# Reordered products and copies in four stages of a four-layer transformer kernel, and a second LayerNorm that turns centred rows

### What does this kernel compute?

```python
# layer 0: self attention, cross attention, MLP
x = x + gate_sa * self_attention(ln(x) * (1 + scale_sa) + shift_sa)
q = ln(x) @ q_w + q_b                      # the second LayerNorm: no scale, no shift
k, v = split(context @ kv_w + kv_b)        # 77 keys
x = x + softmax(mask(q k^T * SCALE)) v @ ca_proj_w + ca_proj_b
x = x + gate_ff * (gelu((ln(x) * (1 + scale_ff) + shift_ff) @ fc1_w + fc1_b) @ fc2_w + fc2_b)
# layer 1: attention in windows of 64, rows rolled by 32; then top-16 cross attention, SwiGLU
# layer 2: self attention with rotary positions, cross attention, tanh-GELU MLP
# layer 3: prototypes, router, experts
nx = ln(x) * gamma + beta
evidence = softmax(nx @ Wq @ (prototype_bank @ Wk)^T * H**-0.5) @ (prototype_bank @ Wv)
combined = concat([nx, evidence, anchor])
probs = softmax(combined @ router_W + router_b)                  # 3 experts
expert_out[e] = silu(combined @ e_w1[e] + e_b1[e]) @ e_w2[e] + e_b2[e]
routed = sum(expert_out[e] * probs[e])
g = sigmoid(silu(combined @ gate_w1 + gate_b1) @ gate_w2 + gate_b2)
return x + g * (routed @ out_w + out_b)
```

### Which lines change?

It does five things.

- Phase 1 (second LayerNorm): ScalarE copies the centred rows out of PSUM without a scale, TensorE turns them and spreads the inverse deviation (into bank 0), and VectorE multiplies the two straight into the input of the q projection. The products of the MLP weights and the mask products around it are put in another order, and VectorE's copies of them follow the multiplication.
- Phase 3 (window attention): ScalarE copies the output weights first and loads the table for Exp after them; TensorE's two idle products come before its waits, and the bias fold of the next phase comes behind the last values and into another bank. One idle product goes.
- Phase 8 (last MLP): its bias product is made while the LayerNorm is waited for, in the place of idle products, with the biases of router and gate.
- Phase 9 (prototypes): the products of `open_router` are no longer between the scores and the hidden products.
- Mixing at the end: the third expert is added like the second, then one product with half the gate, then the sum with x; the separate tile for the third expert's gate goes.

```diff
-        SPREAD = (None, None, 0, BQ, BQ, 0, BQ, 3, 0, 3)
+        SPREAD = (None, 0, 0, BQ, BQ, 0, BQ, 3, 0, 3)
@@ ScalarE: norm, keep_weights, scale_turned @@
-                if p == 1:
-                    act.wait_ge(rstd_done.sem, rstd_done.count(p))
-                    act.activation(XN[:, 0:P], bank(BX, X_AT, X_AT + P), ACT.Copy,
-                                   scale=rstd[:, 0:1]).then_inc(xn_ready.sem, 1)
-                else:
-                    act.activation(XN[:, :], bank(BX, X_AT, NX), ACT.Copy).then_inc(xn_ready.sem, 1)
+                act.activation(XN[:, :], bank(BX, X_AT, NX), ACT.Copy).then_inc(xn_ready.sem, 1)
...
                 if p == 3:
                     keep_out(1, 0, 0)
+                    preload(ACT.Exp, p)
...
+                if p == 1:
+                    act.wait_ge(xnT_done.sem, xnT_done.count(p))
+                    act.activation(XT[:, :], bank(BXT, XT_AT, XT_AT + P), ACT.Copy).then_inc(xt_ready.sem, 1)
+                    return
...
-                if kind == WINDOW:
-                    preload(ACT.Exp, p)
@@ TensorE: normalise @@
                 if p == 1:
                     cols(0, "ada_ff", 0, 2, 3, 400).then_inc(made["cols0_made"], 1)
                     pe.wait_ge(gates_ready[0], 2)
-                    m2_products(0, 0, BQ)
-                    m2_products(0, 2, BSET).then_inc(made["m2_0_made"], 1)
+                    m2_products(0, 0, 2)
                     turn_rows(p)
+                    m2_product(0, 2, BSET)
+                    spread(p)
+                    m2_product(0, 3, BSET).then_inc(made["m2_0_made"], 1)
+                    pe.wait_ge(kept["kv0_kept"], 2)
+                    open_scores(p, 1, 2)
...
                 if p == 8:
                     hidden_first(p)
-                    idle(1, BSET)
+                    open_router()
                     turn_rows(p)
-                    idle(1, BSET)
+                    open_logits()
                     spread(p)
-                    idle(2, BSET)
+
+                    add_bias(2, "m2")
+                    logits_part(2, False)
@@ TensorE: turned_attention @@
-                if PHASES[p] == CROSS:
-                    if p == 1:
-                        pe.wait_ge(kept["kv0_kept"], 2)
-                        pe.wait_ge(kept["cols0_kept"], 1)
-                        open_scores(p, 0, NCH)
-                        pe.wait_ge(kept["m2_0_kept"], 2)
...
                 elif p == 1:
                     out_products(0, "co", BXT, 0).then_inc(made["co0_made"], 1)
+                    open_scores(p, 0, 1)
+                    pe.wait_ge(kept["cols0_kept"], 1)
+                    open_scores(p, 3, NCH)
+                    pe.wait_ge(kept["m2_0_kept"], 1)
+                    open_scores(p, 2, 3)
...
                 if p == 1:
+                    pe.wait_ge(kept["m2_0_kept"], 2)
                     pe.wait_ge(kept["co0_kept"], 1)
@@ TensorE: window_attention @@
                 project(p)
+                idle(2, 2)
                 pe.wait_ge(kept["out1_kept"], 1)
                 pe.wait_ge(kept["fold_kept"], 1)
-                idle(2, 0)
                 scores(p)
...
-
-                pe.matmul(bank(3, 400, 400 + WIDE), w(1, "q"), shift_of(p + 1).broadcast_to([P, WIDE]), start=True,
-                          stop=True).then_inc(made["fold_made"], 1)
                 turn_over(p)
                 pe.wait_ge(pt_last_ready[1].sem, pt_last_ready[1].count(p))
                 values(p, 3, stop=True, j0=2)
+
+                pe.matmul(bank(1, 0, WIDE), w(1, "q"), shift_of(p + 1).broadcast_to([P, WIDE]), start=True,
+                          stop=True).then_inc(made["fold_made"], 1)
                 m2_product(1, 0, 2)
-                idle(1, 0)
                 add_output(p)
@@ TensorE: mlp, open_experts, open_router, proto @@
-                add_bias(l, "m2")
+                if p != 8:
+                    add_bias(l, "m2")
...
-                if step == 0:
-                    pe.matmul(bank(BQ, 0, 512), zero_b[:, :].broadcast_to([P, P]), zero_b[:, :].broadcast_to([P, 512]),
-                              start=True, stop=False, skip_group_check=True)
...
             def open_router():
-                logits_part(2, False)
+
+                pe.matmul(bank(BQ, 0, 512), zero_b[:, :].broadcast_to([P, P]), zero_b[:, :].broadcast_to([P, 512]),
+                          start=True, stop=False, skip_group_check=True)
+                pe.matmul(last_gate, vcol(3, "gate2").broadcast_to([P, P]), ident, start=False, stop=False,
+                          skip_group_check=True)
+
+            def open_logits():
                 pe.matmul(router_logits, vcol(3, "router").broadcast_to([P, P]), ident[:, 0:NE], start=False,
                           stop=False, skip_group_check=True)
-                pe.matmul(last_gate, vcol(3, "gate2").broadcast_to([P, P]), ident, start=False, stop=False,
-                          skip_group_check=True)
...
                 pe.matmul(bank(BXT, 0, NC), ZT[:, :], QK3[:, :], start=False, stop=True).then_inc(ps_done, 1)
-                open_router()
                 pe.wait_ge(h_ready.sem, h_ready.count(PROTO_AT))
@@ VectorE: modulate, keep_then, mix @@
             def modulate(p):
-                dve.wait_ge(xt_ready.sem, xt_ready.count(p) - 1)
-                dve.wait_ge(spread_done.sem, spread_done.count(p) - 1)
+                dve.wait_ge(xt_ready.sem, xt_ready.count(p))
+                dve.wait_ge(spread_done.sem, spread_done.count(p))
+                if p == 1:
+                    dve.tensor_tensor(HT[:, :], XT[:, :], spread_over(p), ALU.mult).then_inc(h_ready.sem, 1)
+                    return
...
             def keep_then(p):
+                if p == 1:
+                    keep_m2(0, 2, BSET)
+                    keep("co0", WO[0, "co"][:, :], bank(BXT, 0, NY))
...
-                for e in range(1, NE - 1):
+                for e in range(1, NE):
                     dve.wait_ge(expert_done, e + 1)
                     dve.wait_ge(mix_done, e)
                     dve.scalar_tensor_tensor(RM[:, :], expert(e), weight[e], RM[:, :], ALU.mult,
                                              ALU.add).then_inc(mix_done, 1)
                 dve.wait_ge(sigmoid_ready, 1)
-                dve.tensor_scalar(TL[:, :], TH[:, :], weight[NE - 1], 0.5, ALU.mult, ALU.mult).then_inc(sigmoid_ready, 1)
-                dve.wait_ge(mix_done, NE - 1)
-                dve.tensor_tensor(RM[:, :], RM[:, :], TH[:, :], ALU.mult).then_inc(mix_done, 1)
+                dve.wait_ge(mix_done, NE)
+                dve.scalar_tensor_tensor(RM[:, :], RM[:, :], 0.5, TH[:, :], ALU.mult, ALU.mult).then_inc(mix_done, 1)
                 dve.wait_ge(ready["x_saved"], 1)
-                dve.wait_ge(mix_done, NE)
-                dve.scalar_tensor_tensor(RM[:, :], RM[:, :], 0.5, XS[:, :], ALU.mult, ALU.add).then_inc(mix_done, 1)
-                dve.wait_ge(sigmoid_ready, 2)
-                dve.wait_ge(expert_done, NE)
-                dve.tensor_tensor(XO[:, :], expert(NE - 1), TL[:, :], ALU.mult).then_inc(mix_done, 1)
-                dve.wait_ge(mix_done, NE + 2)
-                dve.tensor_tensor(XO[:, :], XO[:, :], RM[:, :], ALU.add).then_inc(out_ready, 1)
+                dve.wait_ge(mix_done, NE + 1)
+                dve.tensor_tensor(XO[:, :], RM[:, :], XS[:, :], ALU.add).then_inc(out_ready, 1)
```

More of the change, by code:

```diff
@@ L216, in build @@
         TH = sb("TH", [P, P])
-        TL = sb("TL", [P, P])
         XO = sb("XO", [P, P])
@@ L639, in scale_turned, with modulate @@
                 act.activation(XT[:, :], bank(BXT, XT_AT, XT_AT + P), ACT.Copy, scale=scale).then_inc(xt_ready.sem, 1)
[L641 to L646, removed]
-                if p == 1:
-                    act.activation(HT[:, :], src, ACT.Copy).then_inc(h_ready.sem, 1)
-                    return
-                act.activation(HT[:, :], src, ACT.Identity, bias=AG[:, 0, 0:1],
+            def modulate():
+                act.wait_ge(kept["ada0_kept"], 1)
+                act.wait_ge(xnT_done.sem, xnT_done.count(0))
+                act.activation(HT[:, :], bank(BXT, XT_AT, XT_AT + P), ACT.Identity, bias=AG[:, 0, 0:1],
                                scale=AG[:, 0, 1:2]).then_inc(h_ready.sem, 1)
@@ L816, in _ @@
                     norm(p)
-                if p < 2:
-                    modulate(p)
+                if p == 0:
+                    modulate()
                 elif kind in NORMED:
                     scale_turned(p)
-                if kind == WINDOW:
-                    preload(ACT.Exp, p)
                 if kind == GLU:
@@ L992, in normalise @@
                     out_products(1, "co", 0, NY).then_inc(made["out1_made"], 1)
-                    pe.wait_ge(xt_ready.sem, xt_ready.count(p) - 1)
+                    pe.wait_ge(xt_ready.sem, xt_ready.count(p))
                     first_sum(bank(BK, 0, P), w(1, "qkv", P), p)
@@ L1578, in keep_first @@
                     keep_cols("cols0", 0, 4, 2, 3, "ada_ff", 400)
```

(6 more changed lines are left out.)

### What did one profiled run look like?

One profiled execution on the slowest core, in us unless ns is written; L12 is line 12 of the kernel. 1 busy time (PEld: TensorE's weight loads), 2 busy tenths in 40 slices (PEclk: granted clock), 3 DMA queues, 4 the chain that ended last, 5 costly groups with the idle time before them and its releaser, 6 DMA issues.

```text
span 107.4 us, 2377 instructions; the slowest of 8 cores (106.0 to 107.4 us)
## 1 busy us (share of the span) xinstructions
PE 96.0 (89%) x877; PEld 72.3 (67%) x882; DVE 55.1 (51%) x248; ACT 60.1 (56%) x188; POOL 24.0 (22%) x65
## 2 busy tenths in 40 slices
PE   6949999999999889989789999897998999999970
PEld 2437987688797448469568569456765677488970
DVE  6416864464053695279998525465731443204282
ACT  5613813288446492347769549572813496459650
POOL 7720202000244050200887720210002000212000
PEclk9999999999999999999999999999999999999998
DMA  3699999989100000000000000000000000000000
GB/s 73 138 209 325 348 316 323 379 290 336 80 3 3 6 0 0 0 0 0 0 0 9 3 0 0 0 0 6 0 0 0 6 0 3 0 0 0 6 0 24
DMA packets 1884, 7.75 MB, mean 72 GB/s; under 512 B 464, under 2 KB 1232, under 8 KB 1488
## 3 DMA queue, kind: packets, MB, share of 16 engines
q1 hardware_dynamic: 1728, 7.53, 22.6%
q10 hardware_dynamic: 144, 0.07, 0.2%
HBM read 7.53 MB, written 0.07 MB: 71 GB/s over the span
## 4 chain that ended last, share of the span: by engine, by line
PE 67%; ACT 10%; DVE 8%; DMA 5%; issue 5%; POOL 2%; SPq 1%; DVEq 0%; ACTq 0%
PE PS L893 7%; PE PS L1127 6%; DMA W<-in_w 5%; PE PS L1157 5%; PE PS L906 5%; PE PS L1106 4%; PE PS L1136 4%; PE PS L1166 3%; DVE MX L1634 3%; PE PS L889 3%; ACT square L594 3%; PE PS L1399 2%; PE PS L959 2%; PE PS L965 2%; PE PS L1152 2%
## 5 line engine op out<-in xcount | busy, mean ns | idle before, releaser
L457 POOL TENSOR_TENSOR rstd<-var_eps,minus_half 128x1 f32<-128x1 f32 x10 | 5.6, 556 | 49.3 <-ACT square L594 49.3
L1634 DVE TENSOR_REDUCE MX<-PS 128x4 f32<-128x512 f32 (+2 forms) x20 | 9.8, 545 | 5.4 <-PE PS L1106 4.3
L1569 DVE TENSOR_TENSOR ZT<-XT,PS 128x128 f32<-128x128 f32 x8 | 2.3, 288 | 17.9 <-PE PS L965 9.3
L889 PE MATMUL PS<-zero_b 128*128 128x512 bf16 x28 | 9.8, 448 | 1.5 <-POOL zero_b L446 0.9
L589 ACT ACT_TABLE_LOAD x8 | 10.3, 1283 | 0.1
L693 ACT ACTIVATE E<-PS,MX 128x128 f32<-128x128 f32 (+2 forms) x24 | 6.0, 341 | 7.5 <-DVE MX L1634 7.5
L1127 PE MATMUL PS<-FIRST,MX 128*128 128x128 f32 (+1 forms) x48 | 7.1, 278 | 0.6 <-DVE MX L1634 0.4
L1127 PEld LDWEIGHTS PS<-FIRST,MX 128*128 128x128 f32 (+1 forms) x48 | 5.2, 141 | 1.6 <-DVE MX L1634 1.6
L889 PEld LDWEIGHTS PS<-zero_b 128*128 128x128 bf16 x33 | 3.7, 121 | 3.9 <-issue 2.3
L1136 PE MATMUL PS<-FIRST,E 128*77 128x128 f32 (+1 forms) x34 | 5.6, 279 | 0.6 <-ACT E L693 0.2
L594 ACT ACTIVATE square<-PS 128x129 f32<-128x129 f32 x9 | 2.5, 279 | 6.4 <-PE PS L893 6.4
(11 more groups left out here) (314 smaller groups left out, 245.9 us busy)
## 6 DMA issues: line engine op xcount, KB each, us to landing
W<-in_w SPq DMA_DIRECT2D x1, 2052.5 KB, 22.9
W<-in_w SPq DMA_DIRECT2D x1, 1920.0 KB, 13.6
W<-in_w SPq DMA_DIRECT2D x1, 1600.0 KB, 18.4
W<-in_w SPq DMA_DIRECT2D x1, 768.0 KB, 9.1
W<-in_w SPq DMA_DIRECT2D x1, 320.0 KB, 6.5
W<-in_w SPq DMA_DIRECT2D x1, 192.0 KB, 5.6
W<-in_w SPq DMA_DIRECT2D x1, 128.0 KB, 3.6
TABLES<-in_tables SPq DMA_DIRECT2D x1, 128.0 KB, 14.6
```

What stands on the lines that cost most here:

```text
L457: pool.tensor_tensor(rstd[:, :], var_eps[:, :], minus_half[:, :], ALU.pow).then_inc(rstd_done.sem, 1)
L889: pe.matmul(bank(at, 0, 512), zero_b[:, :].broadcast_to([P, P]), zero_b[:, :].broadcast_to([P, 512]), start=True, stop=True)
L1634: dve.tensor_reduce(MX[:, c, :], bank(c, 0, CH * n).rearrange("p (h k) -> p h k", h=CH), AX.X, ALU.max, negate=True).then_inc(max_done.sem, 1)
```

### How long did it take before?

| what | value |
|---|---|
| device time, median of 3 (range) | 109.29 us (108.95 to 109.29) |
| profiled execution, its own time | 109.17 us |
| span of the profile, slowest core (all cores) | 107.4 us (106.0 to 107.4) |
| busy: TensorE, ScalarE, VectorE, GpSimd | 89%, 56%, 51%, 22% |
| chain that ended last: TensorE, ScalarE, VectorE | 67%, 10%, 8% |
| granted clock of the profiled core | 0.996 |
| window attention: ScalarE's table load | 33.97 to 35.25 us, 1.28 us |
| prototype phase: softmax weights ready on VectorE | 99.09 + 0.26 = 99.35 us |
| last MLP: fourth tanh-GELU ends on ScalarE | 95.03 us |
| last sum on VectorE ends | 105.13 + 0.29 = 105.42 us |

### What did the forecast say?

TensorE, busy 89% of the span with 67% of the chain, often waits or does small work first: 0.38 + 0.4 + 0.2 + 0.1 + 0.4 + 0.2 = 1.7 us, taken as 1.6, gives 107.7 us (107.1 to 108.4).

### Did it help?

The kernel now needs 1.6% less time.

The changed kernel takes 107.42 us (median of 3 runs, 107.37 to 107.43) against 109.29 us: 1.87 us less, ratio 0.9838 with a 95% interval of 0.9809 to 0.9867. The profiled execution itself took 107.42 us beside a span of 105.5 us; before it was 109.17 us beside 107.4 us.

The account below looks back on a forecast made before the run.

Parts of the forecast that it names:

- Second LayerNorm: Phase 1, squares to q projection input: 2.11 us against 1.77 us in the third LayerNorm's form, projection 0.11 us late; gain 0.38 us.
- The queue that the prediction feared: VectorE's copies of the MLP weights, now after the modulation, might lose some of the 1.7 us, so 1.6 us was taken.
- Window attention ahead of the scores: Window attention: with output weight copies before the 1.28 us table load, scores wait only for keys, starting about 0.4 us earlier.
- Fold behind the last values: Window attention: taking the bias fold from between the values gives another 0.2 us.
- Last MLP and prototypes: Bias product moves into waiting time, 0.1 us; three small products no longer precede the hidden products, softmax weights turn 0.4 us earlier.
- Mixing: Last expert's product and sum, one half-scaled product and one sum replace a longer VectorE queue, ending about 0.2 us earlier.
- The fear of a lower clock: TensorE granted 1.2 GHz for a few microseconds of a later stage, ending at about 110.2 us; chance of slower 0.03.

### Why was the prediction right, and which steps missed?

The forecast was 107.7 us, with 107.1 to 108.4 us as its range; measured were 107.42 us. The main cause of the 1.87 us is what was forecast: at places on one chain TensorE stood behind a step of another engine, or did small products ahead of urgent ones, and the change takes these out. The stretches of the timelines that it edits, the same on all 8 cores to 0.03 us, fell by 0.28 (second LayerNorm), 0.35 and 0.22 (window attention), 0.10 (last MLP), 0.35 (prototypes) and 0.07 us (mixing), 1.37 us together, where the forecast had 1.68 us. 0.22 us came from two stretches that it does not edit, and about 0.3 us of the median lie ahead of the first edited instruction, where cores differ by 1.3 us among themselves. So the closeness of the total is partly luck: the forecast terms gave 0.31 us less than forecast, and 0.5 us that it did not have made up for it. With its own terms alone the kernel would have taken about 107.9 us.

- **Second LayerNorm, forecast 0.38, measured 0.28 us.** The mechanism is right: with this part alone in the old kernel the stretch from the LayerNorm's squares to the first maximum of the scores fell from 3.99 to 3.71 us. From the inverse deviation on, the old chain was a scaled copy on ScalarE, a turn and a second copy, 1.10 us to the input of the projection; the new one is a spread on TensorE and a multiplication on VectorE, 0.78 us. The forecast took 0.34 us for this, from the third LayerNorm, and 0.04 of the 0.11 us by which the projection started late, without saying how it came to the share. It put that lateness to the mask products; the old kernel's row names VectorE's copy of the MLP weights as the last releaser, and which of the two held the projection was not tried. The projection did start 0.36 us earlier. What the size left out lies behind it: three mask products now follow the projection on TensorE, and the scores start 0.14 instead of 0.05 us after the queries are ready, which gives back 0.09 us. That the mask products are the reason is argued from their place, and was not tried alone. The queue that the prediction feared, VectorE's copies of the MLP weights, cost nothing on this path. The scaled copy that left the chain took 0.37 us, as its scale is read from a column; the copies without one take 0.27 to 0.28 us. By the Trainium skill's page "ScalarE: Activation LUTs", section "What ACT_TABLE_LOAD costs", each such pointer operand adds about 93 ns; the trace agrees.
- **Window attention ahead of the scores, forecast 0.4, measured 0.35 us.** The prediction gave the gain to the order of table load and copies, after which the scores would wait only for their keys. In the old kernel this holds: the new order alone takes the stretch from the squares of the fourth LayerNorm to the first maximum from 4.54 to 4.19 us. But it is not the only cause, and the prediction missed the other. Moving the two idle products ahead of the waits, alone in the old kernel, also gives 4.19 us; and with the load put back ahead of the copies the changed kernel kept 4.19 us. The loss needed both: copies that came late, and idle products that could not start before them. In each of these kernels the scores start as the last keys are ready, and in the old one 0.36 us after that. The load takes 1.28 us in the trace. The Trainium skill's page "ScalarE: Activation LUTs", section "What ACT_TABLE_LOAD costs", states about 1283 ns for a load, which agrees, and about 1380 ns of drain beside it. No such drain shows here: in the old kernel the first activation behind the load began 0.01 us after it had ended (35.25 and 35.26 us), and the measurement decides.
- **Fold behind the last values, forecast 0.2, measured 0.22 us.** The rest of the window attention, from that first maximum to the next LayerNorm's squares, fell from 6.91 to 6.69 us. In the old kernel the turn of the inverse sums stood behind the fold and started 0.41 us after the start of the last product of values ahead of it, in the new one 0.15 us. This rests on the two traces alone, as the move was not tried by itself. One idle product went with it, and the traces leave no gain to that: from the start of the last product of values to that of the output product there are 0.74 us in both kernels.
- **Last MLP and prototypes, forecast 0.1 and 0.4, measured 0.10 and 0.35 us.** With these moves alone in the old kernel, and VectorE's mixing untouched, the two stretches fell by 0.10 and 0.35 us. The turn of the softmax weights starts 0.15 us after they are ready instead of 0.52 us; the forecast had taken 0.4 of these 0.52 us.
- **Mixing, forecast 0.2, measured 0.07 us.** This is the term that missed most. VectorE's queue is shorter by two instructions, but the chain of dependent ones has five links in both kernels. With one wait in front of it, a dependent instruction of VectorE starts 0.03 to 0.04 us after the one before has ended; in the changed kernel's mixing there are 0.10 to 0.11 us, as each has a second wait, which is an instruction of its own. Without the second waits of the last two instructions the stretch would be 1.93 us (an estimate from these gaps), and the gain the 0.2 us of the forecast. With both waits moved ahead of the sums the two gaps fell to 0.04 us, which shows their price; the whole stretch stayed at 2.07 us, against 2.06 us, since the sums then started 0.15 us later.
- **What was not forecast: 0.22 us in stretches that nothing touches.** In the old kernel two of VectorE's instructions, numbers 59 and 187 in the order of its records, begin 0.13 and 0.36 us later than in the changed one after what they need; the stretches around them are longer by 0.09 and 0.13 us. The second LayerNorm's new form adds two instructions to VectorE ahead of them. With two useless fills at the very start the old kernel gains the same 0.09 and 0.13 us; with one fill it gains 0.13 us in the second stretch and loses 0.29 us in the first, where the late point moves onto an instruction right behind a wait. The new second LayerNorm alone also brought both gains (4.49 and 18.53 us in the two stretches). So it is the position in the instruction stream that counts, which no reading of the dependences could have shown.
- **The fear of a lower clock** for want of idle products did not come true: the granted clock is at 2.4 GHz in every slice, with 0.996 to 1.000 as the mean of each core. TensorE's busy share rose from 89% to 91%, so the idler TensorE that was feared did not come about, and these runs do not test what it would have cost.

### What carries over to other kernels?

Where an engine's work and filler stand on both sides of a wait, ask of each of two moves what the other one leaves of its gain: here either was worth 0.35 us, and both together no more. Count every engine's queue up to the step that ends the wait, not only up to the first instruction that comes earlier, and price an instruction with two waits by the rows of such instructions. Before a gain or loss of a few tenths of a microsecond is given to an edit, look for stretches of the timeline that it does not touch, and shift the instruction stream by one or two harmless instructions to see whether they move.

### What did the runs show of the hardware?

VectorE had two points in its instruction stream that cost time. The two late instructions are 128 apart, and each stood one or two instructions behind a wait that is an instruction of its own; these waits ended at 29.39 and 58.49 us in the old kernel, and the late instructions began at 29.89 and 58.91 us. Their order number stayed and the work moved past it: with one more instruction ahead, number 59 was the product in front of the shift, which then began 0.40 us later (3.18 us of idle time ahead of it instead of 2.78 us), and number 187 was the wait. With two more, number 59 was the wait ahead of the product, while VectorE was idle for 2.8 us anyway, and number 187 one of a running series of replacements. At neither place did it cost anything.

The trace also shows packets of instructions: 7 of one queue, of 16 KB each, and 5 of another, of 8 KB each. The first of the 8 KB packets moves with the late point. On all 8 cores of the old kernel and of the one with one fill more it starts 0.63 to 0.97 us after instruction number 59 has begun (0.68 us on the core shown); with two fills more, and in the changed kernel, it starts between 20.0 and 24.1 us, 4 to 9 us ahead of that instruction. In the old kernel a packet also starts 0.62 to 0.91 us after the second late instruction on each core. So behind each late instruction a fetch follows, after about the same time.

The Trainium skill's page "Runtime: NRT & Kernel Launch", section "Instruction fetch mechanics", says that an engine fetches its own instructions block by block while it runs, in blocks of 16 KiB (256 instructions), and that crossing a boundary is mostly hidden. The changed kernel agrees with hidden, as neither of the two points costs it time. The old kernel differs in two ways: a spacing of 128 instructions, which at 64 bytes an instruction (16 KiB over 256) is the 8 KB of a packet, and 0.36 to 0.40 us where the instruction stands right behind a separate wait. That the late points move with the count of instructions is shown, and that the packets move with them. That the fetch is what holds the instruction back is argued from this, and is not shown.

```profile
q8 instruction: 7, 0.11, 0.5%
...
q14 instruction: 5, 0.04, 0.1%
```

(Queue, packets, MB, share of 16 engines' span, on the page of the changed kernel; the page of the kernel before has the same.)
